# Nine sets of source tiles instead of eight in the adjacency sums beside a maximum gather

### Which function is being tuned?

```python
def _sage_pool(h, src, dst, n, deg, W_pool, b_pool, W_self, W_neigh, b):
    hp = jax.nn.relu(h @ W_pool + b_pool)
    hmax = jax.ops.segment_max(hp[src], dst, num_segments=n)
    hmax = jnp.where(deg[:, None] > 0, hmax, 0.0)
    return h @ W_self + hmax @ W_neigh + b

def _sage_gcn(h, src, dst, n, deg, W_neigh, b):
    msum = jax.ops.segment_sum(h[src], dst, num_segments=n)
    h_neigh = (msum + h) / (deg + 1.0)[:, None]
    return h_neigh @ W_neigh + b
...
h = _sage_pool(h, edge_src, edge_dst, n, deg, W2_pool, b2_pool, W2_self, W2_neigh, b2)
h = _sage_gcn(h, edge_src, edge_dst, n, deg, W3_neigh, b3)
```

### Which lines change?

The first set of three source tiles is cut into a set of one (tile 0) and a set of two (tiles 1 and 2). The set of one is summed beside tiles 1 and 2, over 13 and 12 target tiles, and the set of two beside tiles 3, 4 and 5; all later sets hold the same tiles at the same places. `summed_at` gives for tile q the set and the target tiles that are summed beside it. The queue that loads adjacency pieces now first waits for the last product of the pooling layer.

```diff
-    SETS = [range(q, q + 3) for q in range(0, T - 4, 3)] + [range(T - 4, T)]
+    SETS = [range(0, 1), range(1, 3)] + [range(q, q + 3) for q in range(3, T - 4, 3)] + [range(T - 4, T)]
...
+        def summed_at(q):
+
+            j = set_of(q) - 1
+            if j < 0 or q == T - 1:
+                return j, range(0)
+            beside = [p for p in SETS[j + 1] if p < T - 1]
+            cuts = {2: (0, 13, T), 3: (0, 9, 17, T)}[len(beside)]
+            return j, range(cuts[q - beside[0]], cuts[q - beside[0] + 1])
+
         def sums_of(q):
 
-            if q < 3 or q >= T - 1:
-                return range(0)
-            return (range(0, 9), range(9, 17), range(17, T))[q % 3]
+            return summed_at(q)[1]
...
+                    sp.wait_ge(L["thp"]["mm"], T)
                     for q in range(T):
                         self_rows(q)
-                        set_pieces(q // 3 - 1, sums_of(q))
+                        set_pieces(*summed_at(q))
                     set_pieces(len(SETS) - 1, range(T))
...
             for q in range(T):
                 pooled_and_y(q)
-                set_sums(q // 3 - 1, sums_of(q))
+                set_sums(*summed_at(q))
             set_sums(len(SETS) - 1, range(T))
```

### Where does the old version spend its time?

The page is one execution under the profiler, slowest core; times in us unless marked ns, Lnnn a source line. Parts: engine busy times, 40 slices in busy tenths (PEclk is TensorE's granted clock), DMA queues, the critical chain, the costliest instruction groups (busy, mean ns, idle before and its releaser), DMA issues.

```text
span 2817.3 us, 32362 instructions
## 1 busy us (share of the span) xinstructions
PE 2010.1 (71%) x10926; PEld 1295.5 (46%) x10926; DVE 1620.7 (58%) x2929; ACT 540.8 (19%) x1100; POOL 1526.0 (54%) x1487
## 2 busy tenths in 40 slices
PE   3988555556771999863899999988999516546565
PEld 2544233344331878431344444434888305434354
DVE  7791376664336778225677777757021645656654
ACT  1333123332213534220000000011001101011010
POOL 0005787777776433137777777720001777777763
PEclk9999755556885999986999999999999657777787
DMA  3223646665445989236777777743333334444452
GB/s 116 113 102 109 222 131 173 164 162 163 150 133 130 326 285 333 102 131 207 218 227 224 223 224 225 224 103 117 104 101 105 96 104 142 132 148 133 143 128 86
DMA packets 245587, 454.97 MB, mean 161 GB/s; under 512 B 118029, under 2 KB 148245, under 8 KB 238642
## 3 DMA queue, kind: packets, MB, share of 16 engines
q0 software_dynamic: 88016, 283.11, 33.8%
q1 hardware_dynamic: 63646, 111.60, 11.5%
q10 hardware_dynamic: 93764, 58.28, 6.9%
HBM read 358.46 MB, written 94.48 MB: 161 GB/s over the span
## 4 chain that ended last, share of the span: by engine, by line
PE 31%; POOL 9%; DVE 5%; DMA 5%; issue 4%; DVEq 1%; ACT 0%; SPq 0%; POOLq 0%; ACTq 0%
PE ps_o L1370 14%; POOL G L786 9%; PE ps_o L1418 5%; DMA G<-table,idx 4%; PE ps_T L1350 3%; PE ps_T L1353 3%; PE ps_T L1418 2%; DVE acc L1751 2%; DVE H L2171 1%; PE ps_T L1495 1%; PE ps_o L1495 1%; DVE acc L1757 1%; DMA G<-table_hp,idx 1%; DVE acc L1787 1%; PE ps_m L1454 1%
## 5 line engine op out<-in xcount | busy, mean ns | idle before, releaser
L786 POOL DMA_INDIRECT G<-table,idx x832 | 849.7, 1021 | 258.6 <-issue 211.4
L1757 DVE TENSOR_TENSOR acc<-acc,G 128x256 f32 (+1 forms) x832 | 465.5, 560 | 305.0 <-DMA G<-table,idx 170.4
L786 POOL DMA_INDIRECT G<-table_hp,idx x416 | 441.8, 1062 | 167.8 <-issue 80.4
L1370 PE MATMUL ps_o<-x,wreg 128*128 128x512 bf16 x1875 | 410.0, 380 | 4.0 <-DVE x L2030 4.0
L1751 DVE SCALAR_TENSOR_TENSOR acc<-G,wt,acc 128x256 f32 x416 | 201.6, 485 | 216.1 <-DMA G<-table,idx 150.7
L1370 PEld LDWEIGHTS ps_o<-x,wreg 128*128 128x128 bf16 x1875 | 183.8, 98 | 234.1 <-issue 14.3
L1418 PE MATMUL ps_o<-acc,G 128*128 128x256 bf16 x1700 | 265.5, 274 | 0.0
L718 POOL DMA_INDIRECT table<-H,node_of x25 | 24.0, 961 | 316.9 <-ACT H L1117 316.6
L1197 PE MATMUL ps_o<-wreg,tile_T 128*128 128x512 f32 x400 | 179.9, 603 | 0.0
L1246 PE MATMUL ps_o<-wreg 128*128 128x100 bf16 x588 | 117.8, 370 | 87.0 <-DVE wreg L1863 87.0
L1418 PEld LDWEIGHTS ps_o<-acc,G 128*128 128x128 bf16 x1700 | 167.3, 98 | 20.4
(11 more groups left out here) (295 smaller groups left out, 2977.5 us busy)
## 6 DMA issues: line engine op xcount, KB each, us to landing
table<-G ACTq DMA_DIRECT2D x25, 1024.0 KB, 3.9
wreg<-adj_ranked SPq DMA_DIRECT2D x63, 384.0 KB, 4.5
G<-table,idx POOLq DMA_INDIRECT x832, 2.8
adj<-wreg ACTq DMA_DIRECT2D x13, 800.0 KB, 5.4
adj_ranked<-G SPq DMA_DIRECT2D x25, 416.0 KB, 7.6
G<-adj_ranked SPq DMA_DIRECT2D x25, 416.0 KB, 3.1
wreg<-adj_ranked SPq DMA_DIRECT2D x25, 416.0 KB, 4.8
adj<-acc ACTq DMA_DIRECT2D x12, 800.0 KB, 5.9
```

The lines of the kernel that those rows point to most:

```text
L786: po.indirect_dma_start(out=gathered(width, h, u), out_offset=None, in_=table, in_offset=bass.IndirectOffsetOnAxis(ap=idx[:, kind, r:r + 1 ...
L1370: mm = pe.matmul(sum_bank(j, t)[:, :], piece_of(m, n, z - a)[:, b, (t - a) * P:(t - a + 1) * P], set_part(SETS[j][n - 1 - b], k), start=b ...
L1757: return ve.tensor_tensor(view[:, t, :], view[:, t, :], row, ALU.max if kind == "max" else ALU.add)
```

### What were the times without the change?

| | |
|---|---|
| time, median of 3 | 2822.4 us (2816.23 to 2823.47) |
| profiled execution, its own time | 2819.32 us |
| its span in the trace | 2817.3 us |
| TensorE (PE) busy | 2010.1 us, 71% |
| VectorE (DVE) busy | 1620.7 us, 58% |
| GpSimd (POOL) busy | 1526.0 us, 54% |
| ScalarE (ACT) busy | 540.8 us, 19% |
| mean granted TensorE clock | 0.831 of full speed |

### What was predicted before the run?

TensorE was taken to set the maximum gather's pace from tile 3, with the gather's own pace capping the gain. From 2822.4 us, 6.9 gained less 1 for additions, about 6, gave 2816.5 us, between 2809 and 2823.

### What happened to the run time?

Change in run time: -0.18%.

| | before | with the change |
|---|---|---|
| time, median of 20 runs | 2823.78 us | 2816.9 us |
| lowest to highest | 2815.76 to 2827.32 | 2811.14 to 2824.86 |
| ratio, 95% interval | | 0.9982 (0.9975 to 0.9989) |
| profiled execution, its span | 2817.3 us | 2816.0 us |

The ratio is 5.1 us of gain (0.0018 of 2823.78), between 3.1 and 7.1. The two spans differ by only 1.3 us, because in the trace after, tile 0 starts 5.45 us later (1295.79 against 1290.34 us).

The account below looks back on a forecast made before the run.

Parts of the forecast that it names:

- TensorE is back to back from tile 3 on, and the gather follows it: Maximum gather: from tile 3 TensorE shows no wait until the last tile at 1864.16; VectorE waits 44.4 us for sums.
- The 75 products fit into the waits ahead of tiles 2 and 3: Maximum gather, TensorE's idle stretches of 13.61 and 10.22 us: the moved products, about 16.3 us, take 8.5 and 7.8 us.
- The gather's own pace cuts the gain: Tiles 3 to 5: without waiting for TensorE three tiles need 66.9 us, so tile 6 starts about 6.9 us earlier.
- GpSimd's mean of 1064 ns and its issue: Maximum gather: 1064 ns mean and 80.1 us of issue over 404 gathers bound the gather in the same way.
- The 25 additions on VectorE cost little, some 1 us: Beside tiles 1 and 2: 17.2 us of additions, mostly taken up by buffers and quieter rounds; 1 us left.

### Why was the prediction right?

**The main cause.** The kernel gained 5.1 us (3.1 to 7.1; forecast about 6) because 75 of TensorE's products left a stretch in which TensorE set the pace, and went into waits that TensorE had before it. Of the roughly 16.3 us of work that left tiles 3 to 5, only about 9 us could be gained there, because the gather then set the pace. With those 75 products left out altogether and nothing moved ahead, tile 3 to tile 6 still took 66.10 us, against 64.29 and 64.06 in two traces of the changed kernel and 73.77 and 72.92 in two of the kernel before; and that kernel was 0.9984 (0.9973 to 0.9994) of the kernel before, like the change with 0.9982.

**"TensorE is back to back from tile 3 on, and the gather follows it": right.** Before, TensorE was busy for all of the 73.77 us from tile 3 to tile 6. The Trainium skill's page Perfetto Trace Analysis, section Identifying the Most-Contended Engine, says that the most-contended engine is the one with the highest occupancy, but judges TensorE's headroom by other measures than the busy time of its products. The ranking holds for this stretch (GpSimd was busy for 57.32 us, VectorE for 53.61), while over the whole kernel TensorE's 71% would not have said where a move pays.

Part of the 73.77 us was TensorE's clock, which the prediction did not have. After the wait of 10.22 us ahead of tile 3 the granted clock was 0.90 on average from tile 3 to tile 4, and the stretch took 27.65 us, where the same work from tile 6 to tile 7 took 25.00 us at 1.00. With the waits filled the clock was 1.00 from tile 3 to tile 4 too. This is at most 2.7 us of the 9, and it did not make the gain: with the 75 products left out and the clock still at 0.92 there, tile 0 to tile 6 took 132.79 us, against 132.26 and 132.30 with the change and 140.68 and 139.38 before.

**"The 75 products fit into the waits ahead of tiles 2 and 3": right.** The waits of 13.61 and 10.22 us shrank to 0.98 and 1.07, and tile 0 to tile 3 grew little, from 66.91 and 66.46 us to 67.97 and 68.24.

**"The gather's own pace cuts the gain": right, its size a little off.** The prediction took 66.9 us for three tiles, from the tiles before TensorE became the limit, and so a gain of 6.9 us. Measured in two traces each, the gain from tile 3 to tile 6 was 9.2 us (73.35 - 64.18, means). Some of it pays back what the additions held up ahead of tile 3: from tile 3 to tile 4 VectorE waited only 1.5 and 0.9 us for gathered rows, against 7.5 and 6.9 before, which fits rows that were gathered into the buffers while the folds were held up. Counted from tile 0 to tile 6 the gain was 7.8 us (140.03 - 132.28), where the prediction, less its 1 us for the additions, had 5.9.

With TensorE's sums cut to a ninth in seven of the eight sets, three tiles took 63.7 us on average, so the gather settles somewhat faster than its first tiles show. The difference shows in GpSimd's gathers: their mean was 1090 ns from 1290 to 1358 us in the kernel before and 1025 ns in the later tiles of that kernel with cut sums, and 48 gathers at 65 ns less are 3.1 us. Why the early ones take longer is not shown. The prediction also said that GpSimd's mean of 1064 ns and its issue (80.1 us over 404 gathers) bound the gather in the same way; by them three tiles take 60.6 us (48 x 1.262), so that bound is a looser one.

**"The 25 additions on VectorE cost little, some 1 us": right.** They come to about 17 us of work, but VectorE had idle time there. From tile 1 to tile 3, by its groups of instructions, first with the change and then before (busy us, mean ns, then idle before, with releasers; the first sum for each target is written to H as a copy):

```profile
L1765 DVE TENSOR_TENSOR acc<-acc,G 128x512 f32 x32 | 22.2, 694 | 8.1 <-DMA G<-table_hp,idx 7.3 <-DVE acc L1765 0.8
L2023 DVE COPY H<-ps_o 128x512 f32<-128x512 f32 x22 | 14.8, 680 | 0.0
```

```profile
L1757 DVE TENSOR_TENSOR acc<-acc,G 128x512 f32 x32 | 22.3, 696 | 18.1 <-DMA G<-table_hp,idx 15.9 <-DVE acc L1757 2.3
```

The 22 sums of this window (14.8 us) took about 10 us out of the idle time ahead of the folds, which fell from 18.1 to 8.1. Tile 0 to tile 3 grew by 1.4 us (means of two traces each). With the additions left out it took 67.43 us, 0.7 less than with them, and the kernel was 0.9981 (0.9969 to 0.9993) of the kernel before, so the time shows no gain from leaving them out. How the 1.4 us divides is open: with the additions in place and only the early loads put elsewhere, the same stretch took 67.11 us.

**What the prediction did not have.** The first gather came 1.1 and 1.3 us later against the last pooling product, at 11.05 and 11.20 us where it had been 9.93. The wait that was added to SyncE's queue put the loads of two tiles' rows and two adjacency pieces into the time in which the last pooled rows were scattered, and the gather must wait for those. With the rows loaded early and the pieces after it, the distance was 9.95 us again. The Trainium skill's page DMA: Bandwidth & Descriptors, section SWDGE vs HWDGE vs iDMA, says that transfers issued by GpSimd and those issued by SyncE or ScalarE feed different queues in the same DMA engines, which take turns between them. The trace agrees in that what waited for the last scatter started 4.41 us after its issue with such loads beside it and 3.30 us without; how the DMA engines shared their time is not shown.

**The sum.** 9.2 us gained from tile 3 to tile 6, 1.4 us lost ahead of tile 3, 1.2 us lost ahead of the first gather, and 0.3 us gained from tile 6 to tile 24 (433.14 to 432.84 us) make 6.9 us. The interval of the timed gain, 3.1 to 7.1, holds it. That the forecast of 6 us came out so well is partly luck: a gain sized too small and a price left out offset each other.

### What carries over to other kernels?

Work moved off a limiting engine gains no more than the distance to the next limit, here the gather's own pace: read that limit from a stretch in which the first one does not bind, and expect it to be a few per cent off. Waits that the limiting engine has early in a stage are a good place for its work, and additions on a second engine cost little where that engine was idle for the same rounds. A wait that delays loads can move them onto a transfer that others wait for: look at what is in flight at the new time.

### What was not expected of the hardware?

TensorE's granted clock can fall after the short waits that appear when TensorE stops being the limit, and the length of the wait just before does not decide it. From tile 6 to tile 7 the stretch took 25.06 us at a granted clock of 1.00 in the changed kernel, and in two variants of it (the additions left out; the early loads put elsewhere) 26.75 and 26.76 us at a mean of 0.94, between the levels of 1.2 and 2.4 GHz. In those, TensorE had waited 3.17 and 3.57 us ahead of tile 6. A wait of 3.52 us in the second trace of the changed kernel was followed by 25.05 us at 1.00.

But in both traces of the changed kernel the clock had fallen one tile earlier. From tile 5 to tile 6 its mean was 0.92 and 0.93, after waits of only 2.91 and 2.26 us, where the two variants kept 1.00 after 3.09 and 2.74 us. There TensorE still waited for the gather afterwards (2.44 and 3.52 us ahead of tile 6); from tile 6 on it sets the pace again, and the fall cost the two variants 1.7 us.
